# Latent attention: probabilities and V in fp32, each head's values as two 64x64 fp32 products

### Which function is being tuned?

```python
q = (x @ Wq + bq).reshape(Bv, Tv, N_HEAD, HEAD_DIM)
k = (x @ Wk + bk).reshape(Bv, Tv, N_HEAD, LATENT)
v = (x @ Wv + bv).reshape(Bv, Tv, N_HEAD, LATENT)
qc = jnp.einsum('bthd,dl->bthl', q, Wc)
att = jnp.einsum('bthl,bshl->bhts', qc, k) * SCALE
att = jnp.where(causal[None, None], att, -jnp.inf)
att = jax.nn.softmax(att, axis=-1)
y = jnp.einsum('bhts,bshl->bthl', att, v).reshape(Bv, Tv, N_HEAD * LATENT)
return y @ Wo + bo
```

### What does the change do?

Probabilities and V stay in fp32. The second exponential, both subtractions for the probabilities' low halves, the subtraction for V's low half and the four half-precision tiles go, with the clearing of two of them. A head's values become two fp32 products of 64 rows by 64 weight columns, one for each sequence, on the first and the last 64 rows and columns of the array; the two halves of the loop's emission are taken from heads of different PSUM banks. GpSimd keeps the residual's bias and the layer norm, now without the subtraction between them.

```diff
-        v_hi, v_lo = (sb(n, [P, 4, H, VCOLS], F16) for n in ("v_hi", "v_lo"))
+        v_sb = sb("v", [P, 4, H, VCOLS])
         prob = sb("prob", [P, 2, H, S])
-        p_hi, p_lo = (sb(n, [P, 2, H, 2, S], F16) for n in ("p_hi", "p_lo"))
...
-                    nc.vector.memset(p_hi[:, :, :, :, :].bitcast(F32), 0.0).then_inc(cleared, 1)
-                    nc.vector.memset(p_lo[:, :, :, :, :].bitcast(F32), 0.0).then_inc(cleared, 1)
-                    nc.vector.memset(v_hi[:, :, :, LATENT:VCOLS], 1.0).then_inc(cleared, 1)
-                    nc.vector.memset(v_lo[:, :, :, LATENT:VCOLS], 0.0).then_inc(cleared, 1)
+                    nc.vector.memset(v_sb[:, :, :, LATENT:VCOLS], 1.0).then_inc(cleared, 1)
...
         @block.gpsimd
...
-                for r in range(T):
-                    low_prob(T * n + r, r % 2)
...
+                for half in range(2):
+                    bias_residual(n, i, u, half)
+                if positive(n):
+                    deviations(n - 1, 1 - u)
+                    layernorm(n - 1, 1 - u, range(T))
...
         @block.scalar
...
                 if positive(t - 1):
-                    act.wait_ge(p_lo0_ok, t - 1)
-                    act.wait_ge(p_lo1_ok, t - 1)
+                    act.wait_ge(av_done, t - 1)
                 s = score[t2][:, :, :].rearrange("p a (h q) -> p (a h) q", q=S)
                 nc.scalar.activation(prob[:, t2, :, :], s, ACT.Exp).then_inc(prob_ok, 1)
...
                 if more_v:
-                    high_v(t + 1, slot, 1)
-                if positive(t - 1):
-                    act.wait_ge(av_done, 3 * (t - 1))
-                for b in range(2):
-                    own = slice(64 * b, 64 * b + 64)
-                    nc.scalar.activation(p_hi[own, t2, :, b, :], s[own], ACT.Exp).then_inc(p_hi_ok, 1)
+                    copy_v(t + 1, slot, 1)
...
         @block.vector
...
-                    if positive(t):
-                        low_prob(t - 1, (r + 1) % 2)
...
-                    if after:
-                        low_v(t + 1, (r + 1) % 4, 0)
...
-                    if after:
-                        low_v(t + 1, (r + 1) % 4, 1)
...
             def values(t, t2, slot, maxima):
-                pe.wait_ge(p_lo0_ok, t + 1)
-                pe.wait_ge(p_lo1_ok, t + 1)
-                pe.wait_ge(v_lo_ok, 2 * t + 2)
-                for g, heads in enumerate(HEADS_OF):
-                    if g == 2:
+                pe.wait_ge(prob_ok, t + 1)
+                pe.wait_ge(v_ok, 2 * t + 2)
+                pe.sem_inc(passed, 1)
+                for first, second in ((0, 1), (1, 0), (2, 2)):
+                    if first == 2:
                         pe.wait_ge(mc_done, maxima)
-                    out = values_of(t2, g)
-                    for j, h in enumerate(heads):
-                        hi = p_hi[:, t2, h, :, :].rearrange("p b q -> p (b q)")
-                        lo = p_lo[:, t2, h, :, :].rearrange("p b q -> p (b q)")
-                        nc.tensor.matmul(out[:, j, :], hi, v_hi[:, slot, h, :], start=True, stop=False)
-                        nc.tensor.matmul(out[:, j, :], hi, v_lo[:, slot, h, :], start=False, stop=False)
-                        ins = nc.tensor.matmul(out[:, j, :], lo, v_hi[:, slot, h, :], start=False, stop=True)
-                    ins.then_inc(av_done, 1)
+                        pe.sem_inc(passed, 1)
+                    for j in range(len(HEADS_OF[first])):
+                        for b, g in enumerate((first, second)):
+                            h, own = HEADS_OF[g].start + j, slice(64 * b, 64 * b + 64)
+                            ins = nc.tensor.matmul(values_of(t2, g)[own, j, :], prob[own, t2, h, :], v_sb[own, slot, h, :],
+                                                   start=True, stop=True)
+                ins.then_inc(av_done, 1)
```

More of the change, by code:

```diff
@@ L1763, in latent_attention @@
             "xT_ps", "q_ps", "k_ps", "v_ps", "s_done", "mt_done", "low_done", "av_done", "ot_ps", "y_done"))
[L1764 to L1767, removed]
+        xT_sb, q_hi_ok, k_hi_ok, v_ok, prob_ok, ot_sb = map(sem, (
+            "xT_sb", "q_hi_ok", "k_hi_ok", "v_ok", "prob_ok", "ot_sb"))
+        q_lo_ok, k_lo_ok, max_done, mc_done, lower_done = map(sem, (
+            "q_lo_ok", "k_lo_ok", "max_done", "mc_done", "lower_done"))
         recip_done, scaled, res_done, stat_done, mv_done = map(sem, (
@@ L1926, in _ @@
         def _(pool):
[L1927 to L1931, removed]
             def bias_residual(n, i, u, half):
@@ L1956, in group @@
                 n = 2 * i + u
-                for r in range(T):
-                    low_prob(T * n + r, r % 2)
[L1959 to L1971, removed]
+                for half in range(2):
[3 more added lines that the diff above has]
+                    layernorm(n - 1, 1 - u, range(T))
             run_groups(pool, group)
-            pool.wait_ge(p_lo1_ok, TILES)
             deviations(GROUPS - 1, 1)
@@ L1996, in item, with copy_v @@
                     nc.scalar.activation(k_hi[:, cols], bank[h][:, :], ACT.Identity, bias=bcol[:, 1:2]).then_inc(k_hi_ok, 1)
-            def high_v(t, slot, k):
+            def copy_v(t, slot, k):
                 act.wait_ge(v_ps, 2 * t + k + 1)
                 if positive(t - 3):
-                    act.wait_ge(av_done, 3 * (t - 3))
-                nc.scalar.activation(v_hi[:, slot, 8 * k:8 * k + 8, 0:LATENT],
-                                     bank[k][:, :].rearrange("p (h d) -> p h d", d=LATENT), ACT.Copy).then_inc(v_hi_ok, 1)
+                    act.wait_ge(av_done, t - 3)
+                nc.scalar.activation(v_sb[:, slot, 8 * k:8 * k + 8, 0:LATENT],
+                                     bank[k][:, :].rearrange("p (h d) -> p h d", d=LATENT), ACT.Copy).then_inc(v_ok, 1)
             def copy_oT(t, k):
@@ L2041, in group @@
                     if after:
-                        high_v(t + 1, (r + 1) % 4, 0)
+                        copy_v(t + 1, (r + 1) % 4, 0)
                     exp(t, r % 2, (r + 1) % 4, after)
@@ L2050, in _ @@
             for k in range(2):
-                high_v(0, 0, k)
+                copy_v(0, 0, k)
             run_groups(act, group)
@@ L2069, in item @@
                                                    op0=ALU.add, op1=ALU.subtract).then_inc(k_lo_ok, 1)
[L2071 to L2075, removed]
             def row_max(t, t2):
@@ L2093, in spread_max @@
                                         c.neg_own[0:64, :, :], ALU.mult).then_inc(lower_done, 1)
[L2095 to L2099, removed]
             def scale(t, t2):
-                dve.wait_ge(av_done, 3 * t + 3)
+                dve.wait_ge(av_done, t + 1)
                 if positive(t):
@@ L2143, in group @@
                     t = T * n + r
-                    after = not (is_last(n) and r == T - 1)
                     odd_items = r in (1, 3, 5) and not is_last(n)
@@ L2175, in _ @@
                     item(0, which, h)
-            for k in range(2):
-                low_v(0, 0, k)
             run_groups(dve, group)
-            low_prob(TILES - 1, 1)
             for t in (TILES - 3, TILES - 2, TILES - 1):
@@ L2303, in group @@
                     if after:
-                        pe.wait_ge(v_lo_ok, 2 * t + 1)
+                        pe.wait_ge(v_ok, 2 * t + 1)
                         if r in (1, 3, 5) and not is_last(n):
@@ L2319, in group @@
                     if items and t2 == 0:
-                        pe.wait_ge(v_lo_ok, 2 * t + 3)
+                        pe.wait_ge(v_ok, 2 * t + 3)
                         item(n + 1, ni, nu, r // 2, 0)
```

### What does the profiler show before the change?

The page is one execution under the profiler, slowest core; times in us unless marked ns, Lnnn a source line. Parts: engine busy times, 40 slices in busy tenths (PEclk is TensorE's granted clock), DMA queues, the critical chain, the costliest instruction groups (busy, mean ns, idle before and its releaser), DMA issues. The chain is left out here.

```text
span 1917.9 us, 41380 instructions
## 1 busy us (share of the span) xinstructions
PE 1448.2 (76%) x15285; PEld 979.6 (51%) x15285; DVE 1282.2 (67%) x3068; ACT 808.5 (42%) x1170; POOL 725.2 (38%) x635
## 2 busy tenths in 40 slices
PE   3898478888737444889889888888738777754997
PEld 1666335554436433466666566665524544533665
DVE  5898346767748432788778787887626767754675
ACT  1333155555401111555555555555415555521332
POOL 4577402224233120234454444444410224241565
PEclk9999789999955556999999999999968999966998
DMA  1122345555336103112122021120034556522232
GB/s 44 51 76 71 88 80 143 134 123 133 98 98 193 42 7 101 39 29 45 33 47 56 25 45 51 29 45 12 12 93 104 129 125 159 123 78 67 77 93 62
DMA packets 204945, 146.70 MB, mean 76 GB/s; under 512 B 18724, under 2 KB 177667, under 8 KB 204772
## 3 DMA queue, kind: packets, MB, share of 16 engines
q1 hardware_dynamic: 162660, 122.45, 25.4%
q10 hardware_dynamic: 41600, 20.97, 3.9%
q0 software_dynamic: 512, 0.85, 0.2%
HBM read 70.51 MB, written 26.74 MB: 51 GB/s over the span
## 5 line engine op out<-in xcount | busy, mean ns | idle before, releaser
L1930 POOL TENSOR_TENSOR l_attn_p_lo<-l_attn_prob,l_attn_p_hi 64x1024 f16<-64x1024 f32 x64 | 184.6, 2885 | 379.8 <-ACT l_attn_p_hi L2028 379.8
L538 DVE TRANSPOSE_TENSOR_REDUCE l_xattn_mt<-l_xattn_score 128x32 f32<-128x1024 f32 x128 | 159.0, 1242 | 106.5 <-PE l_xattn_score L692 105.1
L479 ACT ACTIVATE l_xattn_prob<-l_xattn_score 128x1024 f32<-128x1024 f32 x128 | 130.9, 1023 | 187.6 <-PE l_xattn_score L707 187.6
L2019 ACT ACTIVATE l_attn_prob<-l_attn_score 128x1024 f32<-128x1024 f32 x64 | 65.5, 1024 | 170.3 <-PE l_attn_score L2246 170.2
L2262 PE MATMUL l_attn_score<-l_attn_v_hi,l_attn_p_hi 128*128 128x65 f16 x896 | 91.2, 196 | 58.2 <-issue 48.7
L415 POOL TENSOR_SCALAR l_xattn_var_eps<-l_xattn_mv 128x8 f32<-128x8 f32 x16 | 9.8, 610 | 327.5 <-DVE l_xattn_mv L584 327.5
L2213 PE MATMUL l_attn_bank<-l_attn_wv,l_attn_xT 128*128 128x512 f32 x256 | 132.1, 598 | 1.9 <-issue 1.2
L2284 PE MATMUL l_attn_extra<-l_attn_wo,l_attn_oT 128*128 128x128 f32 x1024 | 129.4, 279 | 3.4 <-ACT l_attn_oT L2009 2.5
L2028 ACT ACTIVATE l_attn_p_hi<-l_attn_score 64x1024 f16<-64x1024 f32 x128 | 130.3, 1018 | 1.6
L2284 PEld LDWEIGHTS l_attn_extra<-l_attn_wo,l_attn_oT 128*128 128x128 f32 x1024 | 120.4, 192 | 19.1 <-issue 15.8
L2262 PEld LDWEIGHTS l_attn_score<-l_attn_v_hi,l_attn_p_hi 128*128 128x128 f16 x896 | 83.8, 98 | 66.2 <-issue 62.0
(11 more groups left out here) (355 smaller groups left out, 3822.0 us busy)
## 6 DMA issues: line engine op xcount, KB each, us to landing
q_st<-l_xattn_q_hi SPq DMA_DIRECT2D x128, 64.0 KB
k_st<-l_xattn_k_hi SPq DMA_DIRECT2D x32, 256.0 KB, 5.1
l_xattn_num<-l_xattn_av SPq DMA_DIRECT2D x32, 256.0 KB, 5.2
l_xattn_x_res<-after_l_attn ACTq DMA_DIRECT2D x16, 512.0 KB, 4.0
l_xattn_rec<-l_xattn_recs SPq DMA_DIRECT2D x64, 128.0 KB
after_l_xattn<-l_xattn_y SPq DMA_DIRECT2D x16, 512.0 KB, 6.7
l_ffn_x<-after_l_xattn SPq DMA_DIRECT2D x32, 256.0 KB, 2.8
l_xattn_x<-after_l_attn ACTq DMA_DIRECT2D x12, 512.0 KB
```

The lines of the kernel that those rows point to most:

```text
L479: nc.scalar.activation(prob[:, t2, :], score[t2][:, :, :].rearrange("p a c -> p (a c)"), ACT.Exp)\
L538: nc.vector.tensor_reduce(mt[:, :], score[t2][:, :, :].rearrange("p a (c q) -> p (a c) q", q=32), AX.X, ALU.max, apply_transpose=True).the ...
L1930: nc.gpsimd.tensor_tensor(p_lo[64:128, t2, :, 1, :], prob[64:128, t2, :, :], p_hi[64:128, t2, :, 1, :], ALU.subtract).then_inc(p_lo1_ok, 1)
```

### How long did it take before?

| what | value |
|---|---|
| time, median of 3 runs | 1917.53 us (1907.9 to 1917.78) |
| profiled execution, own time | 1919.62 us |
| its span | 1917.9 us |
| busy: PE, VectorE, ScalarE, GpSimd | 1448.2, 1282.2, 808.5, 725.2 us |
| latent attention's loop, window 770 to 1385 us | 615 us: PE busy 537.33, VectorE 484.32, ScalarE 350.65, GpSimd 274.43 us |
| granted TensorE clock in that window | 0.99 of full speed |

### Did it help?

New time over old: 0.9774, so faster.

With probabilities and V in fp32 and two products per head the kernel took 1869.97 us (median of 4 runs, 1865.77 to 1872.85), and the kernel before, measured with it, 1915.72 us: a ratio of 0.9774, 95% interval 0.9752 to 0.9796, so 2.3% faster. The profiled execution has a span of 1866.8 us against 1917.9 us.

A forecast was written before the change was run, and what follows sets the result against it. The prediction took the order of TensorE's instructions to set the pace in the latent attention stage. With 58 us of waiting and 4 us of clearing back and 38 us of products added, it expected 1894 us, within 1855 to 1960.

The forecast's parts named there:

- at most about 58 us of idle time come back: Latent attention: without the second exponential and V's subtraction, values start right after the maxima, returning at most about 58 us.
- 38 us on the path: Latent attention values: fp32 products take 2.1 us a tile against 1.5, adding 0.6 us a tile, 38 us.
- two steps to 2.1 us: Values of a tile: 64 fp32 passes of about 65 ns, 4.2 us in a row, then halved to 2.1 us.
- the halving: Values on TensorE: two products on the array's diagonal run side by side, so 4.2 us becomes 2.1 us.
- products on four column groups: Cross attention: 32 fp32 passes of 64 columns in 0.65 us, 20 ns each, taken to show groups run side by side.
- The 65 ns for a pass: Values on TensorE: an fp32 pass of 512 columns lasts 0.51 us, so one of 65 columns about 65 ns.
- Some 4 us of clearing two tiles come back: Ahead of the latent attention loop: two tiles need no clearing any more, returning some 4 us.
- VectorE, ScalarE and GpSimd are relieved without effect: Latent attention: the other work removed from these three engines frees engines that did not set the pace; no size given.
- The way to the other side: Values: diagonal products do not overlap, 4.2 us a tile, 173 us added against 62 back, 2029 us; slower had chance 0.25.
- The sum: Whole kernel: 58 plus 4 us back, 38 us added, about 24 us faster, 1894 us.
- its two large terms: Latent attention: about 58 us of TensorE idle time back, and 38 us added by longer fp32 products.

### Why was the prediction right, and where its terms were off?

The cause of the outcome is the wait of TensorE for the low half of the probabilities. Before, TensorE started a tile's values only when GpSimd had subtracted fp16 from fp32 probabilities (3.15 us, on top of ScalarE's second exponential of 2.06 us), though it could have gone on about 1.15 us earlier in the tile read from the trace. With only that subtraction taken out, and the old fp16 products kept, the kernel took 1845.39 us against 1907.29 us: the stretch from the first to the last tile's maxima fell by 60.4 us at the same TensorE busy time. With the subtraction put back into the changed kernel as work that nothing reads it took 1884.99 us; with TensorE waiting for it as well, 1962.28 us. The two runs differ in the wait alone, which is worth 77 us there.

The forecast of 1894 us, 24 us faster, was right in direction and for its own reason; in size it gave about half of the 45.75 us that the medians show. Its interval, 1855 to 1960 us, was wide enough to hold a slowdown too. Point by point:

- "TensorE's order sets the pace, and at most about 58 us of idle time come back." Right in kind, too small in size: with the drain behind the last tile, TensorE's idle time in the stage fell by 69.2 us. The 58.2 us ahead of the products went whole, 53.8 us of them in the stretch and 4.3 us in the drain. The rest stood elsewhere, 5.5 us of it ahead of the transposed maxima, where VectorE's half of the subtraction had held up the residual.
- "The fp32 products take 2.1 us in place of 1.5, 38 us on the path." Right in direction, too large: 2.02 us against 1.48 us, and 29.1 us more busy time in the stretch. Set against the run with the fp16 products and no subtraction, the stretch is 24.6 us longer. Of the two steps to 2.1 us, the halving holds, by two passes (an fp32 product is two) on the two 64x64 corners of the array's diagonal; it was a guess that came true, for the prediction had it only from products on four column groups. Two passes side by side take 58 ns, as one by itself does. The 65 ns for a pass were too many. They scale 0.51 us for 512 columns, half of a timeline row that lasts from the first start to the last end of two passes, while the starts of two such passes lie 0.43 us apart; scaled from that, 65 columns are 55 ns.
- "Some 4 us of clearing two tiles come back." Wrong: nothing. In both traces TensorE's first product of the stage waits for a load of bias rows, 28.28 us before and 28.68 us after, and the clearing ran beside that load. From the first clearing to the first tile's maxima it took 52.0 us before and 52.8 us after.
- "VectorE, ScalarE and GpSimd are relieved without effect." Not quite: with the split and subtraction put back as unread work the stretch was 13.6 us longer, most of it ahead of the transposed maxima, since VectorE's part stands ahead of the residual's addition, for which TensorE's next instruction waits.
- The way to the other side, 2029 us if the diagonal products do not overlap, was the right danger and too dear. With the products of a corner in a row the kernel took 1949.14 us, slower than before by 42 us, but 26 of a tile's 64 passes still ran in pairs. With none in pairs, 64 passes of 58 ns are 3.7 us a tile, 1.7 us more than after the change, which puts the kernel at about 1980 us (an estimate from these numbers; no run shows it).
- The sum was 24 us, and 45.75 us were measured by the medians. The stretch gave 35.8 us, and the drain 4.7 us, 40.5 us together. Of the difference between 24 and 40.5 us, about 11 us are the idle time, 9 us the products and minus 4 us the clearing, so its two large terms erred to the same side. The rest, to the 51.1 us between the two profiled spans and so to the medians' 45.75 us, lies ahead of and behind the stage and is not explained by the change.

The Trainium skill, in "TensorEngine Tiling (Array Packing)", section "Theoretical Speedup", gives up to twice the rate where one dimension is 64 or less. Here both are 64, and two of the four corners are in use; this case's trace comes close to that bound, with 58 ns for a diagonal pair of fp32 passes of 65 columns and 58 ns for one alone.

Why the wait was so long, the prediction did not ask. The trace suggests that its length comes in large part from the division between two engines. These rows of the view of the low half's tile in the kernel before give count, then least, median and longest ns, first and last start:

```profile
L2098 DVE TENSOR_TENSOR l_attn_p_lo<-l_attn_prob,l_attn_p_hi x64: 1174/1218/3061, 776.1 to 1378.3; 64x1024 f16<-64x1024 f32 x64
L1930 POOL TENSOR_TENSOR l_attn_p_lo<-l_attn_prob,l_attn_p_hi x64: 2122/3152/3164, 776.1 to 1378.5; 64x1024 f16<-64x1024 f32 x64
```

GpSimd's half took about 3.15 us in the 48 tiles in which VectorE's half was already running when it began, and about 2.13 us in the 16 others. In 44 of the 48 the values started 0.10 us after it had ended, and TensorE idled 1.16 us ahead of them on average over the 48. In the 16, TensorE itself came to the values later, and idled 0.11 us. So by an estimate from these numbers about 1.0 of the 1.16 us, some 49 of the 58 us, is the time that GpSimd's half lost beside VectorE's. No run keeps the two halves apart in time, so this part is not shown.

### What carries over to other kernels?

Where an engine in order waits for a helper that only serves precision, price the wait and the helper's chain, not only the products: here more expensive products, 0.5 us a tile, paid for themselves because they need no splitting ahead of them. Then ask whether the cheap product without the wait would be better still; here the fp16 products without the subtraction, which leave out a part of the result, bound what a split that is ready in time could still bring: 25 us. Ask also whether the helpers slow one another, before their work is taken out. Small products that sit on different corners of the array should be issued in turn: the same 32 products in runs of one corner cost 79 us more (one run).

### What did the runs show of the hardware?

After an fp32 pass of 65 columns alone on a 64x64 corner the next pass started 58 ns later, and after two passes that started together on the two diagonal corners it was 58 ns as well, at a granted clock of 0.99 to 1.00 of 2.4 GHz in both stretches. Passes of 512 columns on the full array start 0.43 us apart in the same stage, 0.84 ns a column against 0.89 ns for the short pass. Issued in turn, all 64 passes of a tile ran in pairs, 2.02 us; issued in runs of one corner, 26 of 64 did, 3.11 us.

In this stage VectorE and GpSimd slowed each other. In the kernel before, GpSimd's subtraction took about 2.13 us, and 3.15 us where VectorE's was already running; VectorE's took 1.22 us, and about 1.9 us where GpSimd's was already running. The same shows in an instruction that the change leaves alone: the line that spreads the maxima (64x1024, bf16, two inputs from SBUF) is the same before and after the change; these rows of its tile's view give count, then least, median and longest ns, first and last start, before and then after:

```profile
L2092 DVE TENSOR_TENSOR l_attn_lower<-l_attn_mc,neg_own x64: 682/1296/1586, 771.2 to 1371.6; 64x1024 bf16<-64x1024 bf16 x64
```

```profile
L2059 DVE TENSOR_TENSOR l_attn_lower<-l_attn_mc,neg_own x64: 682/683/825, 768.2 to 1332.8; 64x1024 bf16<-64x1024 bf16 x64
```

Its median went from 1296 to 683 ns with no change to the line. In the changed kernel with the unread work put back it took 0.68 us in a tile where GpSimd was done (from 1009.82) and 1.37 us in the next (from 1018.46), where GpSimd's subtraction ran from 1016.12 for 3.17 us. The Trainium skill, in "GPSIMD Engine Reference", section "Specifications", has GpSimd's SBUF interfaces shared with VectorE, with contention where VectorE's instruction has two inputs in SBUF; the two rows agree. In this line it cost no time: the lowering waits behind the values on TensorE. In one tile of the kernel before, the slow line ran from 1037.33 for 1.29 us, to 1038.62, and the values ended only at 1039.66; in one after the change it ended at 1009.69 and the values at 1010.66.

```profile
1037.33 1.29 DVE L2092 TENSOR_TENSOR l_attn_lower<-l_attn_mc,neg_own 64x1024 bf16<-64x1024 bf16 x1
```
